# A four-layer network kernel: weights of 128 columns and six slots in the last convolution, whole-row stores from the scan stage

**Profiler page.** One profiled execution on the slowest core, in us unless ns is written; L12 is line 12 of the kernel. 1 busy time (PEld: TensorE's weight loads), 2 busy tenths in 40 slices (PEclk: granted clock), 3 DMA queues, 4 the chain that ended last, 5 costly groups with the idle time before them and its releaser, 6 DMA issues. The chain is left out here.

```text
span 9310.7 us, 126662 instructions
## 1 busy us (share of the span) xinstructions
PE 7949.4 (85%) x35705; PEld 4952.9 (53%) x35705; DVE 6761.0 (73%) x8479; ACT 4380.2 (47%) x9386; POOL 5323.8 (57%) x2575
## 2 busy tenths in 40 slices
PE   7999999998777775888888888888888888789888
PEld 4666666665666552444444444444444444466666
DVE  3555555555588885999999999999999999833333
ACT  1222222222677763666665666656666666411111
POOL 0000000000688885888788878888787887655554
PEclk9999999999899986999999999999999999889999
DMA  5666565664333332433433333333333334255554
GB/s 137 149 152 151 145 160 143 146 159 112 86 94 99 96 96 73 90 85 83 94 84 85 92 84 84 92 84 92 86 84 84 93 82 95 74 129 136 132 136 127
DMA packets 698168, 1001.88 MB, mean 108 GB/s; under 512 B 436589, under 2 KB 565189, under 8 KB 674885
## 3 DMA queue, kind: packets, MB, share of 16 engines
q1 hardware_dynamic: 660294, 823.48, 36.4%
q10 hardware_dynamic: 31519, 131.36, 5.3%
q0 software_dynamic: 5632, 38.62, 1.8%
HBM read 819.89 MB, written 209.22 MB: 111 GB/s over the span
## 5 line engine op out<-in xcount | busy, mean ns | idle before, releaser
L1689 POOL TENSOR_TENSOR l_hc<-l_h,l_crep 128x1176 f32<-128x1176 f32 x1024 | 2531.7, 2477 | 846.6 <-DVE l_h L1728 437.4
L1497 PE MATMUL l_psum_y<-l_hc,l_ident 128*128 128x392 f32 x6168 | 2298.0, 518 | 87.4 <-DVE l_y L1739 82.0
L446 PE MATMUL l_psum_conv<-l_hi,l_toep 112*128 112x432 f16 (+8 forms) x7680 | 1999.7, 329 | 4.8 <-issue 3.6
L1497 PEld LDWEIGHTS l_psum_y<-l_hc,l_ident 128*128 128x128 f32 x6168 | 1225.3, 201 | 997.0 <-issue 153.9
L1728 DVE TENSOR_TENSOR_SCAN l_h<-l_decay,l_psum_dub 128x1179 f32<-128x1179 f32 x576 | 1502.7, 2609 | 53.5
L1593 ACT ACTIVATE l_decay<-l_delta,l_aneg 128x392 f32<-128x392 f32 x2313 | 1310.4, 611 | 1.2 <-POOL l_delta L1645 0.5
L446 PE MATMUL l_psum_conv<-l_lo,l_toep 112*128 112x432 f16 (+8 forms) x3840 | 1261.2, 328 | 0.0
L402 POOL DMA_DIRECT2D l_x<-in_x x32 | 16.6, 518 | 1983.2 <-DVEq L661 1929.1
L1712 DVE TENSOR_TENSOR l_psum_dub<-l_du,l_psum_b 128x1179 f32<-128x1179 f32 x768 | 1067.0, 1389 | 86.2 <-ACT l_du L1580 48.1
L951 POOL TENSOR_TENSOR l_acc<-l_acc,l_prod 96x1568 f32<-96x1568 f32 x256 | 900.6, 3520 | 198.1 <-ACT l_prod L1067 184.2
L446 PEld LDWEIGHTS l_psum_conv<-l_hi,l_toep 112*128 112x128 f16 x7680 | 761.2, 99 | 470.5 <-issue 9.9
(11 more groups left out here) (247 smaller groups left out, 13657.9 us busy)
## 6 DMA issues: line engine op xcount, KB each, us to landing
l_toep<-taps_l SPq DMA_DIRECT2D x384, 645.8 KB
l_crep<-bc_seq SPq DMA_DIRECT2D x1028, 196.0 KB, 3.6
l_toep<-copies SPq DMA_DIRECT2D x384, 154.0 KB
l_brep<-bc_seq SPq DMA_DIRECT2D x514, 98.0 KB, 3.2
l_x<-x ACTq DMA_DIRECT2D x33, 1344.0 KB, 14.6
out_dram<-l_out ACTq DMA_DIRECT2D x32, 1260.0 KB, 7.7
l_x<-x SPq DMA_DIRECT2D x132, 294.0 KB, 7.0
x<-l_xo SPq DMA_DIRECT2D x390, 98.0 KB, 2.4
```

Of the source, the lines that this page charges most:

```text
L446: last = mm(CV[j][:, i0 * B:(i0 + n) * B], rows_[:, r * PITCH:r * PITCH + OUT], img[:, p, i0 + d:i0 + d + n, c * B:(c + 1) * B], start=(d ...
L1497: last = mm(Yb[k][:, 0:TS], ident[:], hc[:, n % RING, k, :], start=(n == 0), stop=(n == NST - 1))
L1689: nc.gpsimd.tensor_tensor(hc[:, n % RING], h[:, n % 4, :, 1:TE], crep[:, q % CRING, n % CN, :].unsqueeze(1).to_broadcast([128, ND, TS]), A ...
```

**Old kernel.**

- median of 3 runs: 9304.38 us (9300.33 to 9315.34)
- profiled execution: own time / span: 9312.37 us / 9310.7 us
- mean granted TensorE clock: 0.939
- TensorE busy: 7949.4 us (85%)
- VectorE busy: 6761.0 us (73%)
- GpSimd busy: 5323.8 us (57%)
- ScalarE busy: 4380.2 us (47%)
- DMA packets, of them under 512 B: 698168, 436589
- SyncE's and ScalarE's transfers (q1): packets, share of 16 engines: 660294, 36.4%
- chain that ended last: L2057 matmuls / toep transfers: 7% / 4% of the span

**Reference program.**

```python
x = x + _L2_conv_ref(_gn(x), ...)          # scan; x is (16, 192, 56, 56)
x = x + _L3_conv_ref(_gn(x), ...)

# in _L3_conv_ref
x_avg = x.mean(axis=(2, 3)); x_max = x.max(axis=(2, 3))
x_w = gelu(x_avg @ w_avg.T + b_avg + x_max @ w_max.T + b_max)
xr = (x_w[:, :, None] * w_mix[None]).reshape(b, c, 7, 7)
kern = gamma[None] * (xr * Nx) + beta[None]   # Nx: xr's norm over its mean on the channels
out = conv(x.reshape(1, b * c, h, w), kern, padding=3, groups=b * c)
```

**Change tried.** In the scan stage the result tile has rows of 64 in SBUF, whose last eight columns stay zero. One transfer for each image of the pair stores it, gaps and all; the separate gap stores and their tile go. VectorE writes and reads the 56 pixels of a row through a strided view. In the last convolution the weights of each matmul have 128 columns in place of 120, so the tiles are a little longer and are cleared over that length; the transposes put out 128 rows too. `toep` has six slots in place of three.

```diff
 # scan_block
-        gaps = sb("gaps", [128, H * (TAPS3.pitch - W)])
-        xo = sb("xo", [128, ND, TS])
+        xo = sb("xo", [128, ND, TS // W, TAPS3.pitch])
...
                 for b in range(2):
-                    for k in range(ND):
-                        at_rows = x3r[bass.ds(source, 1), b, :, k, j % STEPS * YS:(j % STEPS + 1) * YS, 0:W].rearrange("o c y x -> (o c) y x")
-                        sp.dma_start(at_rows, xo[half(b), k].rearrange("c (y x) -> c y x", x=W)).then_inc(stored, 16)
-
-            def store_gaps(i):
-                for b in range(2):
-                    for k in range(ND):
-                        between = x3r[bass.ds(i, 1), b, :, k, :, W:TAPS3.pitch].rearrange("o c y x -> (o c) y x")
-                        sp.dma_start(between, gaps[half(b)].rearrange("c (y x) -> c y x", x=TAPS3.pitch - W)).then_inc(gaps_stored, 16)
+                    at_rows = x3p[bass.ds(source, 1), b, :, :, j % STEPS * YS:(j % STEPS + 1) * YS].rearrange("o c k x -> (o c) k x")
+                    sp.dma_start(at_rows, xo[half(b)].rearrange("c k y x -> c k (y x)")).then_inc(stored, 16)
...
-                    if j == 2:
-                        store_gaps(i)
...
-                v.scalar_tensor_tensor(xo[:, k, :], Pb[:, 0:TS], vec[:, k, 4:5], xc[:, j % 4, k, :], ALU.add, ALU.add).then_inc(out_done, 1)
+                v.scalar_tensor_tensor(pixels(k), by_row(Pb[:, 0:TS]), vec[:, k, 4:5], by_row(xc[:, j % 4, k, :]), ALU.add, ALU.add).then_inc(out_done, 1)
...
-                    v.bn_stats(o6[:, k, j % STEPS, :], xo[:, k, :])
-                v.tensor_reduce(omx[:, :, j % STEPS], xo[:], AX.X, ALU.max).then_inc(stat_done, 1)
+                    v.bn_stats(o6[:, k, j % STEPS, :], pixels(k))
+                v.tensor_reduce(omx[:, :, j % STEPS], xo[:, :, :, 0:W], AX.XY, ALU.max).then_inc(stat_done, 1)
 # final_block
-    SLOTS = 3
+    SLOTS = 6
...
+    MP = 2 * P3
-        toep = sb("toep", [KP, SLOTS, 2, run], F16)
-        box = sb("box", [KP, t.tile_rows * P3 - run], F16)
+        toep = sb("toep", [KP, SLOTS, 2, run + MP - KP], F16)
+        box = sb("box", [KP, t.tile_rows * P3 - run + MP - KP], F16)
...
-                    last = nc.tensor.transpose(FT[b % 2][0:KP, i * GP:(i + 1) * GP], xg[:, m, 2 * j * P3:2 * j * P3 + KP], ident[0:GP, 0:GP])
+                    last = nc.tensor.transpose(FT[b % 2][:, i * GP:(i + 1) * GP], xg[:, m, 2 * j * P3:2 * j * P3 + MP], ident[0:GP, 0:GP])
...
-                        last = mm(CV[j][c % 2][0:KP, i0 * B:(i0 + n) * B], tile[:, r * P3:r * P3 + KP],
+                        last = mm(CV[j][c % 2][:, i0 * B:(i0 + n) * B], tile[:, r * P3:r * P3 + MP],
```

More of the change, by code:

```diff
@@ L1270, in scan_block @@
         stat_done, stat_stored = sem("stats"), sem("stat_stored")
-        gaps_stored, taps_copied = sem("gaps_stored"), sem("taps_copied")
+        taps_copied = sem("taps_copied")
         block = ctx.enter_context(nc.Block())
@@ L1281, in scan_block, with pixels, by_row @@
         taps3 = mid["taps_l3"].rearrange("c (p z) -> (c p) z", p=2)
-        x3r = mid["x3"].rearrange("(k c) (i b) (y x) -> i b c k y x", c=DC, b=2, x=TAPS3.pitch)
-        YS = TS // W
+        x3p = mid["x3"].rearrange("(k c) (i b) x -> i b c k x", c=DC, b=2)
+        YS = TS // W * TAPS3.pitch
+        def pixels(k):
+            return xo[:, k, :, 0:W]
+        def by_row(x):
+            return x.rearrange("c (y x) -> c y x", x=W)
         def piece(tensor, i, b, j):
@@ L1403, in load_bc @@
                         replicate(brep[half(b), p % 2], j, b * NST + n, 1, b_in[p % 2])
-            sp.sem_inc(stored, 96)
+            sp.sem_inc(stored, 32)
             sp.sem_inc(stat_stored, 32)
-            sp.wait_ge(ready, 13)
+            sp.wait_ge(ready, 12)
             load_gn(0)
@@ L1433, in _ @@
             store_stat(PAIRS)
-            sp.wait_ge(stored, 96 * (PAIRS * STEPS + 2))
-            sp.wait_ge(gaps_stored, 96 * PAIRS)
+            sp.wait_ge(stored, 32 * (PAIRS * STEPS + 2))
             sp.wait_ge(taps_copied, 16 * (PAIRS * STEPS + 1))
@@ L1501, in _ @@
             pe.sem_inc(y_done, RING - BACKLOG)
-            pe.wait_ge(ready, 13)
+            pe.wait_ge(ready, 12)
             for k in range(ND):
@@ L1601, in _ @@
             a_(aneg[:], alog[:], ACT.Exp).then_inc(soft, 1)
-            act.wait_ge(ready, 13)
+            act.wait_ge(ready, 12)
             normalise(0, 0)
@@ L1743, in residual @@
                 if k == 0:
-                    dve.wait_ge(stored, at(i, j + 2, 96))
-                v.scalar_tensor_tensor(xo[:, k, :], Pb[:, 0:TS], vec[:, k, 4:5], xc[:, j % 4, k, :], ALU.add, ALU.add).then_inc(out_done, 1)
+                    dve.wait_ge(stored, at(i, j + 2, 32))
+                v.scalar_tensor_tensor(pixels(k), by_row(Pb[:, 0:TS]), vec[:, k, 4:5], by_row(xc[:, j % 4, k, :]), ALU.add, ALU.add).then_inc(out_done, 1)
             def statistics(i, j):
@@ L1769, in _ @@
             v.memset(zero[:], 0.0).then_inc(ready, 1)
-            v.memset(gaps[:], 0.0).then_inc(ready, 1)
             v.memset(decay[:, :, :, 0], 0.0).then_inc(ready, 1)
             v.memset(bcs[:, :, 0], 0.0).then_inc(ready, 1)
+            dve.wait_ge(ready, 11)
+            v.memset(bcs[0:2 * BROWS // 2, :, 0], 1.0).then_inc(ready, 1)
             dve.wait_ge(ready, 12)
-            v.memset(bcs[0:2 * BROWS // 2, :, 0], 1.0).then_inc(ready, 1)
-            dve.wait_ge(ready, 13)
             dve.sem_inc(dub_done, 1)
@@ L2011, in _ @@
             for half in range(2):
-                sp.dma_start(box[half * P3:half * P3 + W], toeplitz(rows3, half, BOX3, [], t.tile_rows * P3 - run)).then_inc(consts, 16)
+                sp.dma_start(box[half * P3:half * P3 + W, 0:t.tile_rows * P3 - run], toeplitz(rows3, half, BOX3, [], t.tile_rows * P3 - run)).then_inc(consts, 16)
             for channel in range(C):
@@ L2017, in _ @@
                 for half in range(2):
-                    tile = toep[half * P3:half * P3 + W, slot]
+                    tile = toep[half * P3:half * P3 + W, slot, :, 0:run]
                     sp.dma_start(tile, toeplitz(copies3[2 * channel], half, COPY3, [[W * COPY3.len, 2]], run)).then_inc(t_in[slot], 16)
```

**Outcome.** Faster: a run takes 2.4% less time than it did.

The changed kernel takes 9076.95 us (median of 4 runs, 9073.57 to 9078.01) beside 9302.35 us before (4 runs): 0.9763 of the time, 95% interval 0.9749 to 0.9776, or 225 us less.

A forecast was written before the change was run, and what follows sets the result against it. The prediction took TensorE, stopping only for the Toeplitz tile, to set the pace in the last convolution and VectorE in the scan. It summed 9304 - 113 - 25 - 50 + 4 = 9120 us, range 9055 to 9190.

The forecast's parts named there:

- The waits for the Toeplitz tile: Last convolution: six slots remove nearly all TensorE waits for the tile, 105.1 us in 1050 us, scaled to 113 us.
- The clock, lower behind many of the waits: Last convolution: some 55 us left over, put down to stretches at a lower clock; 25 us counted as won.
- Weights of 128 columns bring nothing: Last convolution: no gain, since matmuls of 432 columns start 0.19 us apart and the weight load is already hidden.
- The clearing of six slots: Start of the last convolution: clearing takes 3.62 us longer and delays the first tiles, plus 4 us.
- The scan: GpSimd's waits for its C tile: Scan: 100.7 us of GpSimd waits fit the gap store; buffers soak up part, 50 us taken as won.
- The way to end slower: Scan statistics slowed by strided reads, last convolution short of DMA bandwidth: about 9330 us; slower given 0.02.
- the 184 of the sum: Whole kernel: the forecast's terms, 9304 - 113 - 25 - 50 + 4 = 9120 us.

**Why the prediction was right, and where a term was off.**

The main cause of the 225 us: in the last convolution TensorE waited for its Toeplitz tile once in about six channels, 108.4 us in 30 waits, and ran at 1.2 GHz for some us behind 29 of them, another 71 us. The waits come of a burst: at each, an output store of 1260 KB and an input load of 1344 KB had been issued together, and three slots did not outlast them. Six slots in place of three take both away: alone, in the kernel before, they took it from 9310.5 to 9134.8 us and the stage from 1168.6 to 989.9 us. The scan gave 51 us: there a burst of small stores in SyncE's queue held up the C tile that GpSimd multiplies by.

- **The waits for the Toeplitz tile, made by a burst once in a group of six channels, go with six slots: 113 us won.** Right, by mechanism and size. They were 108.4 us and none is left. That a burst of transfers makes them is shown as well: with three slots and the output store cut from 1260 to 168 KB a group, the waits fell from 84.4 to 0.2 us in 800 us of the stage and the kernel took 9127.0 us.
- **The clock, lower behind many of the waits, comes back: 25 us won.** Right in kind, off in size: this is the term that was mis-sized. It gave 71 us, the 179.0 us by which the time from the first matmul to the end fell, less 108.4 us of waits. Two things made it small. What is left of that time without matmuls, transposes and waits was put at 55 us: 1135 us, less 967 for the matmuls and transposes and 113 for the waits. These turned out as 1138 (9310.7 less 8172.46), 959 and 108 us. The 967 was too high because it charged 0.49 us for four transposes, which is how long they run; the next matmul starts 0.33 us behind them (8240.64 and 8240.97 us in the kernel before). And less than half of the 55 us was counted as due to the waits, where all of the 71 was: the granted clock went from 0.93 to 0.99 when the waits were gone, and with six slots alone the stage came down by the same 178.7 us.
- **Weights of 128 columns bring nothing, as the load is hidden.** Right. Alone they gave 0.9999 of the time (0.9989 to 1.0009), with the weight load down from 134 to 98 ns but hidden behind matmuls 0.18 us apart.
- **The clearing of six slots delays the first tiles: 4 us lost.** Wrong by nearly all of it. The clearing did take 3.6 us more, but the first convolution matmul stood 30.67 us behind its start, and 30.35 us in the kernel before, so 0.3 us was lost. The fixed tile `box`, which TensorE's first work waits for, was issued 7.8 us into the stage in place of 4.2. But its transfers then had the first input load (1344 KB) beside them for less of their time: that load landed 9.0 us into the stage before and 8.5 after. The first transposes started 5.9 us behind the issue of `box` before and 2.6 after. That the input load is what slowed `box` is the likely reading; it was not tried.
- **The scan: GpSimd's waits for its C tile, made by the gap stores once a pair, go, and VectorE wins 50 us.** Right in size, and right that these waits are what the change takes away: 51.3 us, and 51.4 us with the scan's part alone. The cause was told in part only. The prediction gave the waits to the gap stores; put back into the changed kernel, these cost 24 us, not 50. The row stores in six transfers count because they hold the same queue just ahead of them. With the gap stores spread over six steps, and every store kept, the stage took 4493.4 us beside 4541.7 us before and 4490.4 us in the changed kernel. That VectorE's one row of waits for GpSimd's product (49.5 us) was so near the gain is in part luck: its waits for ScalarE rose from 86.8 to 93.6 us, those for TensorE's spread of B fell from 10.5 to 5.3.
- **The way to end slower: strided views that cost VectorE time, and too little DMA bandwidth for deeper slots.** Neither came. VectorE is busy for 6761.0 us in both, and the DMA share of the last convolution rose from 0.54 to 0.64, at 161 GB/s, without a new wait.

By the medians the gain was 225 us, 41 us more than the 184 of the sum; by the two profiled executions, in which the parts can be told, it was 234.8 us, 51 us more: 46 from the clock, 4 from the start, 1 from the scan, 5 ahead of the scan where nothing was edited (part of how executions differ), less 5 for the waits. The clock is the term that counts.

**What to carry to other kernels.**

A wait of a few us on TensorE, where it sets the pace, is to be charged with its own length and with the slower clock behind it: here 108 us of waits cost 179, and only the shortest of the 30 waits (1.98 us) left the clock at 1.00. Where waits come once a group, look in the windows ahead of them for a burst of transfers, and give the tile enough slots to outlast the burst, or split the burst; the mean (0.52 of the DMA engines here) tells nothing of it. What is issued into the queue ahead of an urgent load is part of that load's latency, so many short stores belong spread out, not in one go.

**What the runs showed of the hardware that was not expected.**

- Stores of many short pieces, issued in a row, held the queue at the issue: six gap stores (112 KB each, pieces of 32 B) took 16.77 us to issue, the six row stores (98 KB each, pieces of 224 B) 4.66 us, and two whole-row stores (336 KB each) 1.51 us. It is no fixed price of a store: issued one at a time, each of the 48 gap stores took 0.63 to 0.66 us to issue. What held the later ones of a row back is not shown.
- Buffers hide lateness up to a point and nothing above it. In the first pair a C tile issued 14.5 us behind the first row store made no wait; at 24.8 and 26.6 us GpSimd waited 10.3 and 12.1 us. Further on the price shrinks: GpSimd's eight waits, 100.7 us in all, reached VectorE as 49.5 us and the stage as 51 us; with the gap stores put back into the changed kernel they were 84.4 us in all, and reached VectorE as 33.8 us and the stage as 24 us.
- The two transfers that made the waits in the last convolution did so only together: 30 pairs, issued 0.7 us apart, 30 waits, each ending 15.5 to 17.4 us behind the store. With one of the two cut to 168 KB the waits were 0.7 us in all between 8160 and 9060 us.
- Splitting a burst was worth as much as removing it: 48 us of 51 us in the scan, with every byte still stored.
